# Where VectorE takes a tile's score maxima in the local stack: ahead of the second sum of squares

**Profile.** The page is one execution under the profiler, slowest core; times in us unless marked ns, Lnnn a source line. Parts: engine busy times, 40 slices in busy tenths (PEclk is TensorE's granted clock), DMA queues, the critical chain, the costliest instruction groups (busy, mean ns, idle before and its releaser), DMA issues. The chain is left out here.

```text
span 7094.9 us, 213811 instructions
## 1 busy us (share of the span) xinstructions
PE 6087.0 (86%) x80192; PEld 3598.2 (51%) x80192; DVE 5451.4 (77%) x9914; ACT 4048.9 (57%) x8862; POOL 2458.7 (35%) x1545
## 2 busy tenths in 40 slices
PE   6888688988888888888898889679999678888898
PEld 3333355655555665555565566434444333334555
DVE  6565699999999999999999999875555565554444
ACT  3444477777777777777777777563443334443221
POOL 1000266666666666666666666400000100000000
PEclk8888799999999999999999999889999878888999
DMA  2000122222222222222222222142222110000000
GB/s 70 27 27 27 35 62 56 59 71 59 57 68 62 58 58 72 58 59 69 60 60 63 67 58 61 33 160 72 54 71 55 44 49 26 28 27 28 1 0 12
DMA packets 326501, 370.09 MB, mean 52 GB/s; under 512 B 80208, under 2 KB 219600, under 8 KB 325584
## 3 DMA queue, kind: packets, MB, share of 16 engines
q1 hardware_dynamic: 325584, 357.87, 19.7%
HBM read 115.64 MB, written 39.85 MB: 22 GB/s over the span
## 5 line engine op out<-in xcount | busy, mean ns | idle before, releaser
L1588 POOL TENSOR_TENSOR rot_local<-raw_local,tab_local 128x512 f32<-128x512 f32 x768 | 1288.0, 1701 | 110.7 <-ACT raw_local L1790 96.7
L1629 PE MATMUL pA_local<-wqkv_local,xsT_local 128*128 128x512 f32 x2304 | 1196.0, 615 | 60.8 <-issue 34.4
L1596 POOL TENSOR_TENSOR qk_local<-qk_local,inv_local 128x1024 f32<-128x1024 f32 x384 | 733.9, 1911 | 1089.9 <-DVE inv_local L1952 892.4
L1913 DVE TENSOR_TENSOR qk_local<-raw_local,tab_local 128x512 f32<-128x512 f32 x768 | 1036.6, 1369 | 4.1 <-ACT raw_local L1790 4.1
L1830 ACT ACTIVATE pr_local<-pS_local,mx_local 128x64 f32<-128x64 f32 x3072 | 650.4, 368 | 69.2 <-DVE mx_local L1964 69.1
L1790 ACT ACTIVATE raw_local<-pA_local 128x512 f32<-128x512 f32 x768 | 461.1, 646 | 367.2 <-PE pA_local L1629 352.1
L1958 DVE TENSOR_TENSOR qk_local<-qk_local,rot_local 128x1024 f32<-128x1024 f32 x384 | 657.0, 1711 | 5.9
L832 DVE TENSOR_REDUCE peaks_low_rank<-ring_low_rank 128x1 f32<-128x512 f32 (+3 forms) x608 | 399.8, 663 | 324.4 <-PE ring_low_rank L717 209.1
L920 ACT ACTIVATE prob_low_rank<-s_low_rank 128x1024 f32<-128x1024 f32 (+3 forms) x384 | 311.0, 811 | 485.4 <-PE s_low_rank L770 267.1
L832 DVE TENSOR_REDUCE peaks_rope<-ring_rope 128x1 f32<-128x512 f32 (+3 forms) x608 | 376.5, 659 | 259.5 <-PE ring_rope L717 213.0
L832 DVE TENSOR_REDUCE peaks_mha<-ring_mha 128x1 f32<-128x512 f32 (+3 forms) x608 | 376.6, 659 | 259.2 <-PE ring_mha L717 212.5
(11 more groups left out here) (404 smaller groups left out, 12532.1 us busy)
## 6 DMA issues: line engine op xcount, KB each, us to landing
v_local<-vt_local SPq DMA_DIRECT2D x3072, 64.0 KB
scratch_low<-split_low_rank SPq DMA_DIRECT2D x64, 384.0 KB, 2.6
k_low_rank<-scratch_low SPq DMA_DIRECT2D x128, 128.0 KB
q_low_rank<-scratch_low SPq DMA_DIRECT2D x32, 384.0 KB
k_mha<-scratch_mha SPq DMA_DIRECT2D x96, 96.0 KB
wqkv_local<-in_local_wqkv SPq DMA_DIRECT2D x36, 256.0 KB, 3.4
k_rope<-scratch_mha SPq DMA_DIRECT2D x96, 96.0 KB
q_low_rank<-scratch_low SPq DMA_DIRECT2D x32, 256.0 KB
```

The lines of the kernel that those rows point to most:

```text
L1588: ins_ = pool.tensor_tensor(ro[:, :, m * half:(m + 1) * half], rw[:, :, (1 - m) * half:(2 - m) * half], sine, ALU.mult)
L1596: pool.tensor_tensor(part, part, inv[:, m, :].unsqueeze(2).broadcast_to([P, H, DH]), ALU.mult).then_inc(scaled[m].sem, 1)
L1629: pe.matmul(bank_of(now, "p", j)[:], xsT[a.s % 4][:, 0:P], wqkv[:, j * CW:(j + 1) * CW], start=True, stop=True) \
L1913: dve.tensor_tensor(qk[a.s % 2][:, j, :].rearrange("p (h d) -> p h d", d=DH), raw[:, j, :].rearrange("p (h d) -> p h d", d=DH), table, ALU ...
```

**Starting point.**

| | before |
|---|---|
| median of 3 runs | 7089.53 us (7087.12 to 7101.81) |
| profiled execution | 7096.55 us, span 7094.9 us |
| TensorE matmul | 6087.0 us busy (86%) |
| VectorE | 5451.4 us busy (77%) |
| ScalarE | 4048.9 us busy (57%) |
| GpSimd | 2458.7 us busy (35%) |

**Computes.**

```python
x = attn_layer(shift_tokens(x), Wqkv[i], q_scale[i], k_scale[i], Wo[i]) + x
x = ffn_layer(shift_tokens(x), ln_g[i], ln_b[i], W1[i], b1[i], W2[i], b2[i]) + x

def attn_layer(x, Wqkv, qs, ksc, Wo):
    q, k, v = split(x @ Wqkv)                    # 16 heads of 64
    q, k = l2norm(q) * qs, l2norm(k) * ksc       # needs the sums of squares
    q = q * cos * scale + rotate_half(q) * sin * scale
    k = k * cos * inv + rotate_half(k) * sin * inv
    ...
    # windows of 32 rows look at 64 keys
    sim = jnp.where(mask, -jnp.finfo(sim.dtype).max, sim)
    attn = jax.nn.softmax(sim, -1)               # needs the maxima
    out = jnp.einsum('bhwij,bhwje->bhwie', attn, bv2)
```

**Change tried.** One call moves in VectorE's list of a step, from behind `cosine(a, 3)` to ahead of `roots(a)`. No operation is added, taken away or altered.

```diff
@@ in step() of VectorE, local_stack @@
                     squares(a, 0)
                     add_turned(a, 0)
                     cosine(a, 3)
-                    squares(a, 1)
                 if g and now.stage == 2:
                     hidden(now, 0)
                     hidden(now, 1)
                 if b1_:
                     maxima(b1_)
                 if g and now.stage == 2:
                     hidden(now, 2)
                 if a:
+                    squares(a, 1)
                     roots(a)
                 if g and now.stage == 3:
                     settle_tile(g)
```

**Effect.** Change in run time: +1.1%.

| | before | changed |
|---|---|---|
| median | 7091.6 us (4 runs, 7087.1 to 7101.8) | 7167.6 us (4 runs, 7165.9 to 7181.1) |
| profiled execution | 7096.55 us, span 7094.9 us | 7167.68 us, span 7166.0 us |
| first `roots` to last, 191 steps | 3648.3 us | 3725.6 us |

The ratio is 1.0109, 95% interval 1.0092 to 1.0127: 76 us slower. The last row of the table is the time from the first to the last start of L1938, the first operation of `roots`; it grew by 77.3 us, while the profiled executions as a whole lie 71.1 us apart, so the whole loss is in the local stack.

The account below looks back on a forecast made before the run. VectorE was taken to bound the local stack, busy 956 of 1000 us. The terms 19 + 19 - 10 gave 28 us slower, taken as 23 because TensorE may run ahead after stage 3: 7112 us, range 7080 to 7142.

Parts of the forecast that it names:

- The wait for late scores: Stage 2, without the sum ahead: VectorE waits some 0.8 us for the scores; half stays over 48 steps, costing 19 us.
- The later start of the roots: Roots need a sum just ended: start 0.03 us after it, not 0.08 before; 0.1 us in 192 steps, 19 us.
- The gain at the normalization: Earlier exponentials shorten VectorE's wait at the normalization, about 30 us over 192 steps; a third given back, 10 us.
- The way to the other side: TensorE ahead for good, no late scores, 30 us of normalization waits go, roots cost 19: 7079 us; faster by over 0.2%: 0.18.

**Why the prediction was wrong.**

The prediction was 7112 us, between 7080 and 7142, slower by over 0.2% as likeliest; it was 7167.6 us. The direction and both mechanisms that it gave for the loss (late scores, and roots that start right behind the sum they need) were right, their sizes were half of what came, and a third cost was missing.

**The main cause.** In the local stack VectorE was the bound (956 of 1000 us busy), and the move made it idle or slow at three places without taking any work away. Waits of the maxima for scores that are not ready: 40.8 us, by the time from the end of the operation ahead to their start, summed over 191 steps in the two traces (called the ledger below); with two mask products of TensorE left out, which brings the scores about 0.5 us earlier in each step, the gap fell from 35.2 to 1.8 us and the changed kernel by 29 us to 7138.9 us, while the kernel before, with the same left out, didn't gain (7102.8 us). 17 us of these waits are in the stage in which TensorE's granted clock now fell to half. The start of the roots right behind the sum that they need: 39.5 us in the ledger; with an independent operation put between the two the kernel went from 7167.6 to 7142.2 us. Longer cosine products beside GpSimd: 36.9 us; with GpSimd held back beside the third product the changed kernel fell by 35 us to 7132.5 us, and the kernel before, with the same edit, by 8. The waits that the change shortens elsewhere give back 36 us at two places, and the three don't quite add: with the independent operation and the held GpSimd together the kernel still took 7118.9 us.

**The wait for late scores: "If half of that stays on average, 48 steps of stage 2 cost 19 us."** The step was near for stage 2: the gap there grew by 25 us. It was wrong that only stage 2 would wait. In stage 1 the gap grew by 17 us. I had read one step of each stage, and in that of stage 1 the scores were done about 0.5 us before the end of VectorE's fourth cosine product; over all steps of stage 1 the margin before was 0.4 us, and in half of them (the eighth tile of a batch) it was 0.3 before and turned into a delay of 0.3 us after.

The traces show what ate this margin. In the eighth tiles TensorE, further ahead than before, stood idle for 2.5 us (1.5 before) until GpSimd had scaled k. Behind this its granted clock fell to 0.50 for 3.41 us in 16 of the 24 eighth tiles, and there the scores ended on average 12.15 us after the start of VectorE's sum of the exponentials, and the gap ahead of the maxima was 0.72 us; in the 8 others they ended at 11.31 us, as before the change (11.29, no fall in any of the 24), and the gap was 0.00. With the move in stages 1 and 2 alone the idle time was 1.55 us, the clock fell in 1 of the 24, and all gaps of stage 1 together were 0.6 us. So nearly all of the wait in stage 1 is the price of a slower TensorE clock, which the prediction left out: over all its 47 steps the clock fell in 24, and they hold 14.6 us of gaps, the other 23 -1.1. Why the same idle time of 2.4 to 2.5 us was followed by a fall in one step and not in the next is not shown.

**The later start of the roots: "That is 0.1 us in each of 192 steps, 19 us."** The mechanism was right, the size was half. I took the dependent start from the chain of the roots, 0.03 us after the end, where the wait sits in the operation. Here it sits in a separate record of the queue, ahead of an operation that has a wait of its own, and the start is 0.09 us after (0.18 in stage 2). With the lost overlap of 0.08 us that makes 0.17 us a step, 0.26 in stage 2, some 37 us over all steps, and 39 with the first operation of the roots itself, which took 0.18 us in place of 0.17.

**The gain at the normalization: "I give a third of it back, 10 us."** The waits ahead of the normalization fell by 23 us in the ledger, from 24.7 to 2.4 us in the 3000 us of the view of waits, and those ahead of the feed-forward's residual by another 13. The direction was right, and the gain was over three times as large.

**The missing step.** The prediction took the lengths of VectorE's operations as fixed: "its list for a step keeps all its operations, so the change pays only where it takes away or makes idle time". But a cosine product took 0.68 us alone and 1.7 us beside GpSimd, and both lengths stood in the trace of before. What TensorE and ScalarE would set off by getting ahead was left out: the raw k is copied sooner, GpSimd's wait for the raw tiles falls (75.6 to 25.9 us in 3000), the pause between its rotations closes, and VectorE's third product, which had fitted into the pause, becomes longer. So the gain that the prediction did count, engines running ahead, had a price of its own of the same size, 37 us.

**The way to the other side**, 7079 us, supposed that the scores would never be late and that all waits at the normalization would go. The second nearly came true, the first didn't.

**What to carry to other kernels.**

On the engine that bounds the kernel, an operation that others are waiting for should not be moved ahead of one that nobody waits for before it is known how late its own input comes: the work in front was hiding that lateness. Keep an independent operation between a producer and its consumer on the same engine, above all when several waits stand ahead of the consumer. And before counting what an engine gains by running ahead, see which pauses it closes: a pause of GpSimd may be the only time in which a VectorE product runs at full speed. An engine that gets ahead also waits longer at its next dependency; where that is TensorE, read its granted clock behind the wait.

**What the runs showed of the hardware.**

- A VectorE product of two 128x512 float32 tiles in SBUF took 0.68 us while GpSimd paused and 1.7 to 1.8 us beside its products; an addition over 128x1024 took 1.21 us alone and 2.52 us beside GpSimd's scaling. Sums over SBUF (1.21 us) and maxima over PSUM (0.68 us) had the same length in all these kernels. The Trainium skill, "GPSIMD Engine Reference", 1. Specifications, says that the two engines share the interfaces to SBUF, with contention for VectorE instructions that have two SBUF inputs; the trace agrees, with these numbers.
- Of two operations on VectorE the second started 0.08 us before the end of the first when independent, 0.03 us after it when it waited for it itself, and 0.09 us after it when the wait stood in a record of its own ahead (0.26 us where two such records and a register operation stood between).
- TensorE's granted clock was 0.50 for 3.41 us behind 2.1 to 2.7 us of idle time in 16 of 24 steps and stayed at 1.00 behind 2.4 to 2.5 us in the 8 others; behind 1.0 to 1.8 us, in the same steps before the change, it never fell. Idle time alone didn't decide it: in other steps of the changed kernel the clock fell behind 1.3 to 1.9 us in 8 of 23, and behind 1.3 to 2.1 us it did not in the other 15. At 0.50 two 128x512 products took 1.91 us in place of 1.02.
- Holding GpSimd back for one product made the tuned kernel 8 us faster, 7080.0 against 7088.0 us.
